# Fused residual chain on one core: other slots for the adapters' products, tiles and laplacian rows from the fifth batch on

**Profiler page.** The page is one execution under the profiler, slowest core; times in us unless marked ns, Lnnn a source line. Parts: engine busy times, 40 slices in busy tenths (PEclk is TensorE's granted clock), DMA queues, the critical chain, the costliest instruction groups (busy, mean ns, idle before and its releaser), DMA issues.

```text
span 1776.2 us, 25759 instructions
## 1 busy us (share of the span) xinstructions
PE 1654.6 (93%) x7522; PEld 738.3 (42%) x7522; DVE 1314.3 (74%) x2017; ACT 933.3 (53%) x2079; POOL 857.0 (48%) x1087
## 2 busy tenths in 40 slices
PE   3879899899999999999899999999999998999997
PEld 1334344344444444444344444444444443444443
DVE  7897778687776868687775877878677786877433
ACT  4544444465555555555565555646555455555541
POOL 2444556464444646455452655546454464644112
PEclk8989999999999999999999999999999999999999
DMA  9154564877555575666556566565757456575422
GB/s 308 49 136 102 97 140 107 192 136 159 107 99 124 117 160 114 147 124 113 133 113 143 112 135 127 108 146 127 155 101 161 81 114 146 112 137 107 83 57 50
DMA packets 555267, 221.22 MB, mean 125 GB/s; under 512 B 503490, under 2 KB 520162, under 8 KB 552440
## 3 DMA queue, kind: packets, MB, share of 16 engines
q1 hardware_dynamic: 552576, 212.24, 56.4%
q10 hardware_dynamic: 2552, 7.34, 1.1%
HBM read 80.04 MB, written 16.78 MB: 55 GB/s over the span
## 4 chain that ended last, share of the span: by engine, by line
PE 30%; DVE 24%; issue 13%; POOL 12%; DMA 8%; SPq 6%; ACT 6%; DVEq 0%; POOLq 0%; ACTq 0%
PE phi L1146 11%; PE hp L1131 11%; POOL tiny L585 5%; DMA late<-late 5%; DVE xr L872 4%; PE fp L1220 4%; DVE late L872 4%; DVE tiny L907 3%; DVE y L872 3%; POOL lh L585 2%; POOL xr L585 2%; DVE hl L872 2%; DMA x3t<-hl 2%; SPq L487 2%; DVE la L872 2%
## 5 line engine op out<-in xcount | busy, mean ns | idle before, releaser
L1131 PE MATMUL hp<-w1s,x3t 128*128 128x512 f16 x3072 | 709.4, 381 | 16.3 <-ACT hp L710 16.2
L1146 PE MATMUL phi<-w2s,late 128*128 128x512 f16 x3072 | 714.3, 383 | 4.8 <-DVE w2s L872 4.8
L585 POOL TENSOR_TENSOR tiny<-tiny 128x1 f32<-128x1 f32 x544 | 263.5, 484 | 674.0 <-DVE tiny L876 434.8
L1131 PEld LDWEIGHTS hp<-w1s,x3t 128*128 128x128 f16 x3072 | 301.0, 98 | 384.7 <-issue 29.3
L1146 PEld LDWEIGHTS phi<-w2s,late 128*128 128x128 f16 x3072 | 302.8, 99 | 375.7 <-issue 19.7
L872 DVE SCALAR_TENSOR_TENSOR late<-hp,late 128x512 f16<-128x512 f32 x256 | 174.6, 682 | 166.0 <-ACT late L724 166.0
L718 ACT ACTIVATE hp<-hp 128x512 f32<-128x512 f32 x256 | 148.6, 581 | 217.9 <-PE hp L1131 217.6
L710 ACT ACTIVATE hl<-xr 128x512 f16<-128x512 f32 x120 | 75.5, 629 | 294.3 <-DVE xr L872 286.7
L710 ACT ACTIVATE late<-hp 128x512 f16<-128x512 f32 x256 | 152.8, 597 | 138.7 <-DMA late<-late 132.3
L872 DVE SCALAR_TENSOR_TENSOR xr<-y,tiny,xr 128x512 f32<-128x512 f32 x128 | 171.7, 1341 | 20.9 <-issue 18.8
L724 ACT ACTIVATE late<-hp 128x512 f16<-128x512 f32 x256 | 151.6, 592 | 0.0
(11 more groups left out here) (140 smaller groups left out, 1673.6 us busy)
## 6 DMA issues: line engine op xcount, KB each, us to landing
xin<-in_x SPq DMA_DIRECT2D x16, 1024.0 KB
out<-xr SPq DMA_DIRECT2D x48, 256.0 KB, 3.0
wraw<-in_L_cond_W SPq DMA_DIRECT2D x32, 256.0 KB, 3.2
xin<-in_x SPq DMA_DIRECT2D x32, 252.0 KB
wraw<-in_L_cond_down_w SPq DMA_DIRECT2D x16, 256.0 KB, 2.9
wraw<-in_L_cond_up_w SPq DMA_DIRECT2D x16, 256.0 KB, 3.3
vec<-in_L_cond_ln_g SPq DMA_DIRECT2D x16, 256.0 KB, 3.9
vec<-in_L_cond_ln_b SPq DMA_DIRECT2D x16, 256.0 KB, 5.3
```

The lines of the kernel that those rows point to most:

```text
L585: pool.tensor_tensor(out_, a, b, op).then_inc(done, 1)
L1131: last = pe.matmul(h, x3t[:, u, k, j * P:(j + 1) * P], w1s[:, v, k, cols], start=False, stop=(k == NT - 1 and u == 1), skip_group_check=is ...
L1146: last = pe.matmul(phi[:, n % 2], ht[:, q % 4, u, k], w2s[:, v, NT * fc + k], start=(fc == 0 and k == 0 and t == 0), stop=(fc == FB - 1 an ...
```

**Timings so far.**

| | before |
|---|---|
| median of 3 runs | 1776.71 us (1774.88 to 1778.76) |
| profiled execution, its own time | 1778.0 us |
| its span in the trace | 1776.2 us |
| mean granted TensorE clock | 0.976 |
| TensorE matmul busy | 1654.6 us (93%) |
| VectorE busy | 1314.3 us (74%) |
| ScalarE busy | 933.3 us (53%) |
| GpSimd busy | 857.0 us (48%) |
| bytes moved by DMA | 221.22 MB, mean 125 GB/s |

**Reference program.**

```python
# x: (16, 512, 512); per batch m: coefficients zX, zY, zR, and two adapter ids
x = x + zX*lap_x(x) + zY*lap_y(x) + zR*x*(1-x)                  # laplacian step, reflected edges
x = x + LN(x + relu(x @ Wd1[id] + bd1) @ Wu1[id] + bu1)*g + b   # adapter 1, bottleneck of 128
x = x + LN(x + relu(x @ Wd2[id] + bd2) @ Wu2[id] + bu2)*g + b   # adapter 2
# last step: per batch l
h   = LN(gelu(x @ W1 + b1))            # 512 -> 2048
phi = LN(h @ W2 + b2)                  # 2048 -> 512
s   = (1 - a[l])*s + a[l]*phi          # every fourth batch: s = LN(gelu([s, ckpt] @ Wt + bt))
x   = x + s
```

**Change tried.** Slots are counted from the first slot of the batch ahead of m (16(m-1)). Batches one to three after the first, m = 1, 2 and 3, keep the slots that they had. For m from 4 on:

| events | slots before | slots after |
|---|---|---|
| T of the first adapter, four tiles | -5, -3, 0, 1 | -5, -4, -2, -1 |
| D and first U of the first adapter | 3 and 4 | 2 and 4 |
| T of the second adapter | 5, 6, 7, 8 | 5, 6, 7, 8 |
| D and first U of the second adapter | 10 and 11 | 10 and 12 |
| T for the last step | 12, 14, 16, 18 | 13, 16, 18, 19 |
| laplacian rows LP (from slot 16(m-2)) | 5, 8, 11, 14 | 4, 6, 8, 9 |
| L0, two slots behind LP | 7, 10, 13, 16 | 6, 8, 10, 11 |

The weight split CW of the first adapter moves from slot 1 to 0. Two things change for all batches. The input load, which was seven DMA issues in one slot, is eight issues, four in each of two slots that follow one another. And ScalarE copies the bias of a block into PSUM (`seed`) right behind the gelu of the block two ahead of it, ahead of the other events of that slot, where it did so at the start of the next slot.

```diff
-FIRST = {1: (2, 3, 4, 5), 2: (0, 1, 2, 3)}
+ADAPT = {1: ((2, 3, 4, 5), 6, 7, 12, 13, (14, 16, 18, 20)), 2: ((0, 1, 2, 3), 4, 5, 11, 12, (13, 15, 17, 19)),
+         3: ((-5, -3, 0, 1), 3, 4, 10, 11, (12, 14, 16, 18))}
 def place_front(m):
-    b = 16 * (m - 1)
-    for j, c in enumerate(FIRST.get(m, (-5, -3, 0, 1))):
-        SLOT[b + c].append(("T", 0, m, j))
-    b += (0, 3, 1)[m] if m < 3 else 0
-    at = lambda c, *events: SLOT[b + c].extend(events)
-    at(2 * (m == 1), ("LV", 2 * m))
-    at(0, ("LU", 2 * m))
-    at(1, ("CW", 2 * m))
-    place_bias(at, 2, 2 * m)
-    at(3, ("D", 0, m, None), ("XG", 0, m, 0), ("LR", 2 * m + 1))
+    t0, d0, u0, d1, u1, t2 = ADAPT.get(m, ((-5, -4, -2, -1), 2, 4, 10, 12, (13, 16, 18, 19)))
+    at = lambda c, *events: SLOT[16 * (m - 1) + c].extend(events)
+    for j in range(NT):
+        at(t0[j], ("T", 0, m, j))
+    at(max(u0 - 4, 2 * (m == 1)), ("LV", 2 * m))
+    at(u0 - 4, ("LU", 2 * m))
+    at(d0 - 2, ("CW", 2 * m))
+    place_bias(at, u0 - 2, 2 * m)
+    at(d0, ("D", 0, m, None))
+    at(u0 - 1, ("XG", 0, m, 0), ("LR", 2 * m + 1))
     for j in range(NT):
         if m >= SEEDED_UP:
-            at(3 + j, ("US", 0, m, j))
-        at(4 + j, ("U", 0, m, j))
+            at(u0 - 1 + j, ("US", 0, m, j))
+        at(u0 + j, ("U", 0, m, j))
         if j + 1 < NT:
-            at(4 + j, ("XG", 0, m, j + 1))
-        at(5 + j, ("T", 1, m, j))
-    at(8, ("LV", 2 * m + 1), ("LU", 2 * m + 1), ("CW", 2 * m + 1))
-    b = 16 * (m - 1) + ((0, 2, 1)[m] if m < 3 else 0)
-    place_bias(at, 9, 2 * m + 1)
-    at(10, ("D", 1, m, None), ("XG", 1, m, 0))
+            at(u0 + j, ("XG", 0, m, j + 1))
+        at(u0 + 1 + j, ("T", 1, m, j))
+    at(u0 + 4, ("LV", 2 * m + 1), ("LU", 2 * m + 1), ("CW", 2 * m + 1))
+    place_bias(at, u1 - 2, 2 * m + 1)
+    at(d1, ("D", 1, m, None))
+    at(u1 - 1, ("XG", 1, m, 0))
     for j in range(NT):
         if m >= SEEDED_UP:
-            at(10 + j, ("US", 1, m, j))
-        at(11 + j, ("U", 1, m, j))
+            at(u1 - 1 + j, ("US", 1, m, j))
+        at(u1 + j, ("U", 1, m, j))
         if j + 1 < NT:
-            at(11 + j, ("XG", 1, m, j + 1))
-        at(12 + 2 * j, ("T", 2, m, j))
+            at(u1 + j, ("XG", 1, m, j + 1))
+        at(t2[j], ("T", 2, m, j))
@@ place_lap
     if m > 1:
-        at({2: 5, 3: 4}.get(m, 1), ("LX", m))
-    for r, c in enumerate({1: (16, 17, 18, 19), 2: (11, 13, 15, 17), 3: (8, 10, 12, 14)}.get(m, (5, 8, 11, 14))):
+        for h in range(2):
+            at({2: 5, 3: 4}.get(m, 1) + h, ("LX", m, h))
+    for r, c in enumerate({1: (16, 17, 18, 19), 2: (11, 13, 15, 17), 3: (8, 10, 12, 14)}.get(m, (4, 6, 8, 9))):
         at(c, ("LP", m, r))
         at(c + 1 + (m > 2), ("L0", m, r))
@@ sync: load_x(m, half)
-                for dst, rws in ((xin[:, 1:NT + 1], rows_of(src)),
-                                 ... three parts for the row above, three for the row below
+                for dst, rws in (((xin[:, 1:3], rows_of(src)[:, 0:2]),
+                                  ... three parts for the row above),
+                                 ((xin[:, 3:NT + 1], rows_of(src)[:, 2:NT]),
+                                  ... three parts for the row below))[half]:
@@ scalar
             for g in sorted(SLOT):
-                if 0 <= g + 1 < NQ and is_seeded(g + 1):
-                    seed(g + 1)
                 for e in SLOT[g]:
                     early(e)
                 if 0 <= g < NQ:
                     hidden(g)
+                if 0 <= g + 2 < NQ and is_seeded(g + 2):
+                    seed(g + 2)
                 for e in SLOT[g]:
                     event(e)
```

More of the change, by code:

```diff
@@ L60, in place_bias @@
         at(c, ("UD", w))
+ADAPT = {1: ((2, 3, 4, 5), 6, 7, 12, 13, (14, 16, 18, 20)), 2: ((0, 1, 2, 3), 4, 5, 11, 12, (13, 15, 17, 19)),
+         3: ((-5, -3, 0, 1), 3, 4, 10, 11, (12, 14, 16, 18))}
 def place_front(m):
-    b = 16 * (m - 1)
-    for j, c in enumerate(FIRST.get(m, (-5, -3, 0, 1))):
-        SLOT[b + c].append(("T", 0, m, j))
-    b += (0, 3, 1)[m] if m < 3 else 0
-    at = lambda c, *events: SLOT[b + c].extend(events)
-    at(2 * (m == 1), ("LV", 2 * m))
-    at(0, ("LU", 2 * m))
-    at(1, ("CW", 2 * m))
-    place_bias(at, 2, 2 * m)
-    at(3, ("D", 0, m, None), ("XG", 0, m, 0), ("LR", 2 * m + 1))
+    t0, d0, u0, d1, u1, t2 = ADAPT.get(m, ((-5, -4, -2, -1), 2, 4, 10, 12, (13, 16, 18, 19)))
[8 more added lines that the diff above has]
+    at(u0 - 1, ("XG", 0, m, 0), ("LR", 2 * m + 1))
     for j in range(NT):
         if m >= SEEDED_UP:
-            at(3 + j, ("US", 0, m, j))
-        at(4 + j, ("U", 0, m, j))
+            at(u0 - 1 + j, ("US", 0, m, j))
+        at(u0 + j, ("U", 0, m, j))
         if j + 1 < NT:
-            at(4 + j, ("XG", 0, m, j + 1))
-        at(5 + j, ("T", 1, m, j))
-    at(8, ("LV", 2 * m + 1), ("LU", 2 * m + 1), ("CW", 2 * m + 1))
-    b = 16 * (m - 1) + ((0, 2, 1)[m] if m < 3 else 0)
-    place_bias(at, 9, 2 * m + 1)
-    at(10, ("D", 1, m, None), ("XG", 1, m, 0))
+            at(u0 + j, ("XG", 0, m, j + 1))
[4 more added lines that the diff above has]
+    at(u1 - 1, ("XG", 1, m, 0))
     for j in range(NT):
         if m >= SEEDED_UP:
-            at(10 + j, ("US", 1, m, j))
-        at(11 + j, ("U", 1, m, j))
+            at(u1 - 1 + j, ("US", 1, m, j))
+        at(u1 + j, ("U", 1, m, j))
         if j + 1 < NT:
-            at(11 + j, ("XG", 1, m, j + 1))
-        at(12 + 2 * j, ("T", 2, m, j))
+            at(u1 + j, ("XG", 1, m, j + 1))
+        at(t2[j], ("T", 2, m, j))
     if m + 1 < L:
-        at(10, ("LR", 2 * m + 2))
+        at(d1, ("LR", 2 * m + 2))
 def place_lap(m):
@@ L151 @@
     -1: [("XG", 1, 0, 1), ("W1", 3), ("X", 2, 0), ("XL", 2, 0), ("L0", 0, 3), ("U", 1, 0, 1)] + chunks("CS", 9, 13),
-    0: [("X", 2, 1), ("U", 0, 0, 2), ("X", 0, 3)] + chunks("CS", 13, 16) + [("CA",), ("LX", 1)],
+    0: [("X", 2, 1), ("U", 0, 0, 2), ("X", 0, 3)] + chunks("CS", 13, 16) + [("CA",), ("LX", 1, 0), ("LX", 1, 1)],
     1: [("XG", 0, 0, 3), ("XL", 2, 1), ("XL", 0, 3), ("CB",), ("X", 1, 2), ("D", 0, 0, 3), ("CM",)],
@@ L417, in _, with load_x @@
         def _(sp):
-            def load_x(m):
+            def load_x(m, half):
                 wait(sp, l0x, m * NT)
                 src = x[m]
-                for dst, rws in ((xin[:, 1:NT + 1], rows_of(src)),
[L423 to L426, removed]
+                for dst, rws in (((xin[:, 1:3], rows_of(src)[:, 0:2]),
+                                  (xin[1:P - 1, 0], src[3:D - 8:NT]), (xin[P - 1:P, 0], src[D - 5:D - 4]),
+                                  (xin[0:1, 0], src[1:2])),
+                                 ((xin[:, 3:NT + 1], rows_of(src)[:, 2:NT]),
+                                  (xin[0:P - 2, NT + 1], src[NT:D - 4:NT]),
+                                  (xin[P - 2:P - 1, NT + 1], src[D - 4:D - 3]),
+                                  (xin[P - 1:P, NT + 1], src[D - 2:D - 1])))[half]:
                     sp.dma_start(dst, rws).then_inc(xin_ld, 16)
@@ L512, in event @@
                 if e[0] == "LX":
-                    load_x(e[1])
+                    load_x(*e[1:])
                 if e[0] == "BL":
@@ L556, in _ @@
                 sp.dma_start(ids[:, n], spread(t)).then_inc(s_ids, 16)
-            load_x(0)
+            load_x(0, 0)
+            load_x(0, 1)
             sp.wait_ge(s_ids, 32)
@@ L663, in lap @@
                 if r == 0:
-                    pool.wait_ge(xin_ld, (m + 1) * 112)
+                    pool.wait_ge(xin_ld, (m + 1) * 128)
                 if m == 1:
@@ L849, in lap @@
                     act.wait_ge(s_coef, 6)
-                    act.wait_ge(xin_ld, (m + 1) * 112)
+                    act.wait_ge(xin_ld, (m + 1) * 128)
                 wait(act, l0x, i - 1)
@@ L1040, in first_lap @@
                 if r == 0:
-                    dve.wait_ge(xin_ld, 112)
+                    dve.wait_ge(xin_ld, 128)
                 dve.tensor_tensor(x1[:, r], xin[:, r], xin[:, r + 2], ALU.add).then_inc(l0v, 1)
```

**Effect.** Change in run time: +0.52%.

| | before | after |
|---|---|---|
| median | 1775.91 us (1774.88 to 1778.76, 4 runs) | 1785.05 us (1783.3 to 1788.75, 4 runs) |
| span in the trace | 1776.2 us | 1786.9 us |
| mean granted TensorE clock | 0.976 | 0.975 |
| TensorE busy | 1654.6 us | 1658.6 us |
| VectorE busy | 1314.3 us | 1370.9 us |

The ratio after to before is 1.0052, with a 95% interval of 1.0031 to 1.0072: the changed kernel is slower by about 9 us.

A forecast was written before the change was run, and what follows sets the result against it. The prediction took TensorE to bound the kernel: 30 us of removed waits and 11 us from the clock give 41 us off 1776.7, less 3 us of new waits leaves 38 us, so 1739 us, range 1725 to 1763 us.

The forecast's parts named there:

- TensorE sets the time, and only its idle time and the clock can be won: Where the change acts, TensorE bounds the kernel: 99.70 us of matmuls per hundred without a wait, 94.20 around batch eight.
- 30 of 41 us of waits are removed by longer leads: TensorE's waits from 375 us on for bottleneck tile (18.5 us), bias copy (12.2) and transposed tile (10.3): 30 us go.
- New waits are 3 us, since the laplacian rows are off the path: Denser turns and later third transposes add 3 us of waits; the rows take only off-path VectorE and GpSimd time.
- The bias copy passes the events of a slot and its waits go: The bias copy ahead of a block passes a slot's events, which covers most of its 2.7 us.
- The clock gives 11 us back: Matmuls following a larger wait run slower, an estimated 1.7 us; eight or so such waits removed, hence 11 us.
- The strongest way to the other side: Laplacian rows hold GpSimd, VectorE, ScalarE back; 12 batches wait 5 us more, 60 against 41 us, near 1796; slower 0.06.

**Why the prediction was wrong: the waits that were to go were a late VectorE, met in another place.**

**The main cause.** VectorE is late over the slots of an adapter's up-products, and TensorE waits for it wherever the two next meet. The change packed the laplacian rows into slots 4, 6, 8 and 9, beside the first adapter's layer norms, which made VectorE later still: GpSimd's operations of the rows held up VectorE's, and VectorE was busy for 1370.9 us against 1314.3 us with the same 2017 instructions. The kernel before with these row slots alone took 1.0208 of its time; the changed kernel with the rows spread again took 0.9994.

**TensorE sets the time, and only its idle time and the clock can be won: right.** The span grew by 10.7 us; TensorE's waits behind 350 us grew by 8.0 us and its busy time by 4.0 us. With GpSimd's part of the laplacian rows cut to 8 of 512 columns (the rest of the sums left out), the waits fell from 57.9 to 11.3 us and the busy time by 15.5 us, 62.1 us together, and the span by 62.4 us.

**30 of 41 us of waits are removed by longer leads: right for these waits, wrong in worth.** The 18.5 us that up-products waited for the bottleneck tile and the 10.3 us that down-products waited for the transposed tile are gone in the changed kernel, and the waits for the bias copy fell by 5.6 us, 34.4 us in all.

**New waits are 3 us, since the laplacian rows are off the path: this is the step that failed.** There were 43.0 us of new waits: 23.6 us more for the weight split ahead of the second down-product (24.4 us, where there had been 0.8 us) and 19.4 us more for the seeds (20.3 us against 0.9), which ScalarE writes behind copies that wait on VectorE. Two things made VectorE late there. The first is the leads themselves. TensorE's pause at the first up-product had given VectorE time: slot 4 took TensorE 8.06 us in the mean before, and 5.83 us, its length without a wait, after. The second is the rows: slots 4 to 6 took VectorE 25.5 us in the mean against 23.9 us, counted from its operation on one block of hidden columns to that on the next. So VectorE took up the hidden block of slot 7 a mean of 11.2 us after TensorE had ended it, where it had been 9.3 us. The waits at slot 10 show the two apart: 14.8 us before, 24.6 us with the leads and the rows spread, 34.8 us with the packed rows alone, 35.0 us with both.

**What the leads and the rows are worth in time.** With the rows spread at slots 5, 8, 11 and 12 and all else as changed, the kernel took 0.9994 of the time of the kernel before (0.9982 to 1.0006): the longer leads, with the bias copy's new place, bring nothing. Of the 47 us between the 38 us forecast as won and the 9 us lost, by the ratios, some 37 us are the gain that did not come and 10 us the packing of the rows. The packed rows alone cost 1.0208 (1.0188 to 1.0228), some 37 us; with all of the change it is 1.0052. So beside packed rows the same leads do win, some 28 us.

**The bias copy passes the events of a slot and its waits go: wrong.** They fell only from 16.2 to 10.6 us. With the copy put back at the start of the next slot they were 31.8 us, with 4.0 us for the weight split, against 10.6 and 24.4 us: this sum stays at 35 to 36 us. The copy's place chose which of the two waits TensorE would see. It had a price as well: with the copy put back the waits for the seeds were 13.4 us in place of 20.3 us, and the ratio was 1.0012 (0.9997 to 1.0028). So part of the slowdown may be the copy's; the parts of two single changes that meet on the same late engine need not add up.

**The clock gives 11 us back: not reached, and summed wrongly.** Eight waits at 1.7 us each are 13.6 us and not 11. The granted clock stayed at 0.975 against 0.976. But the term was not empty. With the rows spread, TensorE was busy for 6.2 us less than in the kernel before, at a clock of 0.982 against 0.976, though its waits summed to 6.4 us more: they were 52 short ones in place of 30 longer ones. About half of the 11 us came there, and the new waits took it.

**How the rows cost it: mostly through GpSimd's hold on VectorE's operations.** With VectorE's own part of the rows cut to 8 columns the time fell to 0.9951 of the kernel before, by 1.0 points; with GpSimd's part cut, to 0.9690, by 3.6 points, and VectorE was busy 107.6 us less without having one operation less. That run takes away the rows' work on GpSimd altogether, and the kernel before had this work too, so the 3.6 points are its whole price and not that of packing. What packing adds shows in one and the same operation, `late<-late,coef,rows`, a step of the recurrence with two SBUF operands and no part of a row. Its mean was 893 and 892 ns in the two kernels with spread rows, 1156 and 1164 ns in the two with packed rows, and 742 ns with GpSimd's part cut. Slot 4, into which the packing puts a row's work on GpSimd and none on VectorE, took VectorE 7.78 and 7.55 us with spread rows, 9.63 us with packed rows, also when VectorE's own part was cut, and 7.37 us with GpSimd's part cut.

So the main cost is that VectorE's operations with two SBUF operands take up to 1.8 us beside a GpSimd operation and 0.74 us alone, in the slots in which VectorE is the late engine. The Trainium skill, SBUF — State Buffer, section Who interferes with whom, states that a VectorE instruction with two SBUF inputs contends with a GpSimd instruction that reads SBUF, and that the pair of ports they share is an exclusive lock. The trace agrees: `xr<-y,tiny,xr` started at 680.42 us, 0.14 us behind a GpSimd sum that ended at 681.54 us, and took 1.67 us; with GpSimd idle it took 0.74 us; `late<-hp,late`, with its other operand in PSUM, kept a mean of 681 to 684 ns in all kernels. Cutting GpSimd's part also frees GpSimd sooner for the results that VectorE reads from it; this was not separated by a run. From 480 to 1640 us the changed kernel's trace shows 3.9 us of VectorE waiting for GpSimd, 0.4 us for reciprocal roots and 3.5 us for rows, and none of ScalarE waiting for it, so that this part should be small, but it is argued from the trace and not shown.

**The strongest way to the other side** named the rows, one or two slots apart, holding GpSimd, VectorE and ScalarE back, with 60 us against the 41 us won. That is the mechanism that came, at a chance of 0.06, without GpSimd's hold on VectorE. By the kernel with the row slots alone it is worth 37 us, not 60. The two numbers must not be set against each other as if they were independent: with the row slots alone the waits for the bottleneck tile and the transposed tile had already fallen from 28.8 to 6.6 us.

What stays open: what the bias copy's place costs (ratio 1.0012 with it back, against 1.0052), what the split of the input load does, which no run took alone, and what GpSimd's part of the rows costs in the kernel before, where no run cut it.

**What to carry to other kernels.**

- A wait that ends with a late result is not removed by a longer lead when the engine behind it is the overloaded one over the next slots. Sum that engine's time over the slots up to the next point where the bottleneck meets it (here 9.3, 7.5 and 8.5 us in slots of 5.8 us); if it exceeds the slots, the pause comes back there.
- Work of GpSimd that reads SBUF is not free beside VectorE operations with two SBUF operands. Compare the mean time of one and the same VectorE operation between placements (893 and 1156 ns here) before moving GpSimd's work, even where GpSimd is half idle. One that was slow already, as `xr<-y,tiny,xr` with 1336 and 1321 ns, tells nothing of the change.
- Where one cause can end in several waits, compare all waits between kernels, not one line: 31.8 + 4.0 and 10.6 + 24.4 us were the same loss at two products, and a third line, the seeds, differed. Compare the bottleneck's busy time beside it: 56.3 and 57.9 us of waits went with 1648.4 and 1658.6 us of TensorE.

**What the runs showed of the hardware that was not expected.**

GpSimd's share was unexpected in size: shortening 48 laplacian rows on an engine that was 48% busy saved 62.4 us of span, more than shortening VectorE's own half of the rows, 23.0 us. The stretch by GpSimd is large even for small operations: VectorE's operations on one column, `tiny<-tiny`, took a mean of 292 ns in the changed kernel, 195 ns in the one before, and 172 ns with GpSimd's part cut.

How little the size of VectorE's operation matters shows where VectorE's part of a row was cut to 8 columns. The same operation took 0.22 us with GpSimd idle, and 1.23 us when it started inside an operation of GpSimd; it ended 0.03 us behind that:

```profile
687.13 0.22 DVE L877 SCALAR_TENSOR_TENSOR la<-x,coef,la 128x8 f32<-128x8 f32 x1
...
701.16 1.71 POOL L590 TENSOR_TENSOR xr<-xr,vec 128x512 f32<-128x512 f32 x1
701.67 1.23 DVE L877 SCALAR_TENSOR_TENSOR la<-x,coef,la 128x8 f32<-128x8 f32 x1
```
